# TensorE takes features, queries and sums of every second pair in the reverse order, and loads a register ahead of the turned logits

**Profile.** The page is one execution under the profiler, slowest core; times in us unless marked ns, Lnnn a source line. Parts: engine busy times, 40 slices in busy tenths (PEclk is TensorE's granted clock), DMA queues, the critical chain, the costliest instruction groups (busy, mean ns, idle before and its releaser), DMA issues. The chain is left out here.

```text
span 2382.1 us, 52883 instructions
## 1 busy us (share of the span) xinstructions
PE 1963.8 (82%) x9157; PEld 1203.4 (51%) x9158; DVE 1674.9 (70%) x2842; ACT 1362.0 (57%) x4886; POOL 1220.3 (51%) x1259
## 2 busy tenths in 40 slices
PE   5959999999999995687999999999999501499994
PEld 2435555555555553334555555555555301466663
DVE  7848888888888883685888888888888456622221
ACT  1318787888787884122887888787888401121110
POOL 4345565656565561453655556565665053045553
PEclk9979999999999996798999999999999555599997
DMA  5578888888888884466888888888888476123333
GB/s 160 160 177 252 254 253 253 250 258 251 252 255 253 249 257 132 120 174 206 255 248 250 252 254 252 252 254 246 256 251 255 147 204 191 39 50 57 55 55 85
DMA packets 346598, 480.96 MB, mean 202 GB/s; under 512 B 65992, under 2 KB 279697, under 8 KB 346484
## 3 DMA queue, kind: packets, MB, share of 16 engines
q0 software_dynamic: 87648, 238.07, 37.7%
q1 hardware_dynamic: 258900, 242.35, 32.9%
HBM read 402.70 MB, written 97.79 MB: 210 GB/s over the span
## 5 line engine op out<-in xcount | busy, mean ns | idle before, releaser
L827 POOL DMA_INDIRECT e_work<-kv_table,e_si x880 | 895.5, 1018 | 647.4 <-PE e_ps_s L874 422.0
L846 PE MATMUL e_ps_e<-e_we,e_ft 112*128 112x256 f32 x3520 | 885.4, 395 | 42.0 <-DMA e_ft<-in_ft 40.7
L925 ACT ACTIVATE e_work<-e_work 128x64 f32<-128x64 f32 x3520 | 888.4, 335 | 11.4
L846 PEld LDWEIGHTS e_ps_e<-e_we,e_ft 112*128 112x128 f32 x3520 | 638.3, 191 | 257.1 <-issue 174.0
L982 DVE TENSOR_TENSOR e_work<-e_work,e_ps_e 128x1024 f32<-128x1024 f32 x440 | 535.2, 1216 | 33.4 <-PE e_ps_e L846 16.7
L993 DVE TENSOR_TENSOR e_prod<-e_work,e_ps_q 128x512 f32<-128x512 f32 x440 | 301.8, 686 | 166.7 <-issue 117.8
L859 PE MATMUL e_ps_q<-q,e_hotT 64*128 x880 | 306.1, 428 | 71.5 <-issue 70.2
L943 ACT COPY e_q_odd<-q 64x256 f32 x440 | 176.9, 402 | 244.3 <-issue 185.7
L874 PE MATMUL e_ps_s<-e_work,e_seg 128*64 128x264 f32 x1760 | 298.9, 419 | 12.1 <-issue 12.1
L862 PE MATMUL e_ps_q<-e_q_odd,e_hotT 64*128 64x256 f32 x880 | 306.6, 428 | 0.0
L1000 DVE TENSOR_REDUCE e_lg<-e_prod 128x8 f32<-128x512 f32 x440 | 299.9, 682 | 3.0
(11 more groups left out here) (260 smaller groups left out, 1677.3 us busy)
## 6 DMA issues: line engine op xcount, KB each, us to landing
e_ft<-in_ft SPq DMA_DIRECT2D x880, 112.0 KB, 3.5
partials<-e_res SPq DMA_DIRECT2D x440, 132.0 KB
e_drow<-local_dst SPq DMA_DIRECT2D x176, 80.0 KB
e_work<-kv_table,e_si POOLq DMA_INDIRECT x880
kv_table<-first_outs SPq DMA_DIRECT2D x25, 256.0 KB
skip<-skip_table SPq DMA_DIRECT2D x2, 3200.0 KB, 15.0
kv_table<-middle_outs SPq DMA_DIRECT2D x25, 256.0 KB
w<-in_w1x SPq DMA_DIRECT2D x8, 512.0 KB
```

The costliest lines, as they stand in the source:

```text
L827: nc.gpsimd.indirect_dma_start(work[:, par, i, p, KAT:SLOT], None, tables["kv"], bass.IndirectOffsetOnAxis(si[:, par, g:g + 1], 0), bounds ...
L846: mm = nc.tensor.matmul(ps_e[:, pair_slot(par, p), i], ft[:, par, i, p, c], we[:, c], start=(c == 0), stop=(c == 1))
L925: mul = nc.scalar.activation(row[:, h * HW:h * HW + C], row[:, VAT + h * C:VAT + (h + 1) * C], ACT.Copy, scale=row[:, h * HW + C:(h + 1) * ...
```

**Old kernel.**

| | before |
|---|---|
| median of 3 runs | 2386.46 us |
| profiled execution, its own time | 2384.22 us |
| span of its records | 2382.1 us |
| mean granted TensorE clock (share of full) | 0.916 |
| TensorE matmul (PE) busy | 1963.8 us, 82% |
| VectorE (DVE) busy | 1674.9 us, 70% |
| ScalarE (ACT) busy | 1362.0 us, 57% |
| GpSimd (POOL) busy | 1220.3 us, 51% |
| DMA, mean over the span | 202 GB/s |

**Computes.**

```
e = edge_attr @ We                       # features
kj, vj = k[src] + e, v[src] + e          # gathered rows joined with features
logits = sum(q[dst] * kj) / 8            # per head, 4 heads of 64
m  = segment_max(logits, dst)
ex = exp(logits - m[dst])
a  = ex / segment_sum(ex, dst)           # the division comes later
agg = segment_sum(vj * a, dst)           # sums
```

**Modification.** For pairs of PSUM slot 0 the order on TensorE stays features, queries, sums; for pairs of slot 1 it becomes sums, queries, features, so that equal kinds of two neighbouring pairs meet. The window register is loaded outside `queries`: for a slot 0 pair its own between features and queries, and that of the next, slot 1 pair between queries and sums. The turning of the logits stands behind that load in even stages, and behind the features in odd ones; the turning back of the maxima moves behind the first features or sums of a stage. In even stages VectorE takes the first product ahead of the two scans.

```diff
-            def queries(u, par, p):
+            def queries(u, par, p, window):
                 pair = u * PAIRS + p
-                window = window_of(te, u, 0, p)
...
-                    queries(0, 0, 0)
-                if has_c:
-                    turn_maxima(u)
+                    queries(0, 0, 0, window_of(te, 0, 0, 0))
+                window = window_ahead(u, 0, has_a) if par == 1 else None
                 for p in range(PAIRS):
-                    if has_a and p + 2 < PAIRS:
-                        features(u, par, half2, p + 2)
-                    elif has_a and not is_last(u):
-                        features(u + 1, 1 - par, half2 + par, p + 2 - PAIRS)
-                    if has_a and p + 1 < PAIRS:
-                        queries(u, par, p + 1)
-                    elif has_a:
-                        turn_logits(u, par)
-                        if not is_last(u):
-                            queries(u + 1, 1 - par, 0)
-                    if has_c and p:
-                        sums(u - 1, 1 - par, p - 1)
-                    elif has_c and not early(u, 2):
-                        sums(u - 2, par, PAIRS - 1)
+                    if pair_slot(par, p) == 0:
+                        features_ahead(u, par, half2, p, has_a)
+                        window = window_ahead(u, p, has_a)
+                        if has_a and p + 1 == PAIRS:
+                            turn_logits(u, par)
+                        if has_c and p == 0:
+                            turn_maxima(u)
+                        queries_ahead(u, par, p, has_a, window)
+                        if p + 1 < PAIRS:
+                            window = window_ahead(u, p + 1, has_a)
+                        sums_behind(u, par, p, has_c)
+                    else:
+                        sums_behind(u, par, p, has_c)
+                        if has_c and p == 0:
+                            turn_maxima(u)
+                        queries_ahead(u, par, p, has_a, window)
+                        features_ahead(u, par, half2, p, has_a)
+                        if has_a and p + 1 == PAIRS:
+                            turn_logits(u, par)
+
+            def window_ahead(u, p, has_a):
+                if has_a and p + 1 < PAIRS:
+                    return window_of(te, u, 0, p + 1)
+                if has_a and not is_last(u):
+                    return window_of(te, u + 1, 0, 0)
...
@@ VectorE @@
                     join(u, par, half2, 0)
+                if has_a and par == 0:
+                    product(u, par, 0)
                 if has_c:
                     scan(u, False)
                     scan(u, True)
-                if has_a:
+                if has_a and par == 1:
                     product(u, par, 0)
```

More of the change, by code:

```diff
@@ new lines, in window_ahead, with features_ahead @@
+            def window_ahead(u, p, has_a):
[3 more added lines that the diff above has]
+                    return window_of(te, u + 1, 0, 0)
+            def features_ahead(u, par, half2, p, has_a):
+                if has_a and p + 2 < PAIRS:
+                    features(u, par, half2, p + 2)
+                elif has_a and not is_last(u):
+                    features(u + 1, 1 - par, half2 + par, p + 2 - PAIRS)
@@ L915, in _, with queries_ahead, sums_behind @@
+            def queries_ahead(u, par, p, has_a, window):
+                if has_a and p + 1 < PAIRS:
+                    queries(u, par, p + 1, window)
+                elif has_a and not is_last(u):
+                    queries(u + 1, 1 - par, 0, window)
+            def sums_behind(u, par, p, has_c):
+                if has_c and p:
+                    sums(u - 1, 1 - par, p - 1)
+                elif has_c and not early(u, 2):
+                    sums(u - 2, par, PAIRS - 1)
             stages(te, stage)
```

**Effect.** New time over old: 1.0043, so close to no change.

The changed kernel took 2394.15 us (median of 6 runs), the kernel before, over six runs too, 2385.53 us: a ratio of 1.0043, with a 95% interval of 1.0031 to 1.0055. So it became slower by 0.4%. The profiled execution took 2393.18 us, its records span 2391.0 us, 8.9 us more than before.

A forecast was written before the change was run, and what follows sets the result against it. The prediction took TensorE to bound the edge passes. About 67 us from the register load and 20 to 40 us from fewer switches made about 95 us, less some 20 us for new waits: 2311 us, between 2262 and 2372.

The forecast's parts named there:

- In the edge passes TensorE sets the pace: Edge passes: TensorE, busy 190.36 of 200 us against VectorE's 170.89 and ScalarE's 163.10, was taken to bound the stages.
- The register load: TensorE, between turned logits and next queries: loading the window register before the wait saves 0.77 us a stage, about 67 us.
- Fewer switches between kinds of work: TensorE, neighbouring pairs: features meet features and sums meet sums, saving one switch per pair, 20 to 40 us over 440 pairs.
- New waits should take back some 20 us: Little room on VectorE and DMA, and one PSUM buffer for unevenly spaced queries, cost some 20 us of the gain.
- The strongest way to the other side: Two register loads in a slot 0 pair stall TensorE 0.5 us in 220 pairs: 110 us, near 2405 us; slower 0.13.

**Why the prediction was wrong.**

The prediction said faster, 2311 us, with 0.80 for that side; the kernel became slower by 0.4%, from 2385.53 to 2394.15 us. **The main cause has two parts: SyncE's stream of DMA issues, about 17.1 us a stage without a pause, already bounded the edge passes, so TensorE's saving had no effect; and in every second stage the reversed order puts the sums of a half's first pair ahead of their weighing, a wait of about 1.4 us, which costs the small rest.** With the register load ahead of the turned logits as the only change, the kernel took 2379.5 us against 2381.4 for the kernel before on the same chips, ratio 0.9988. With that load moved and three DMA issues a stage taken off SyncE it took 2326.2 us, and with the three issues taken off the kernel before alone, 2367.9 us, against 2382.0 for the kernel before on the same chips. With the pair that has this wait put back into its old order, all else as changed, the kernel took 2381.7 us, ratio 1.0000: the loss was gone, and no gain came.

- **"In the edge passes TensorE sets the pace."** This is the step that failed. It was read from 190.36 us of TensorE busy in 200, against less on VectorE, ScalarE and the DMA engines. That comparison leaves out SyncE, for which the page has no busy row. Its timeline of issues repeats over two stages after 34.14 us in the kernel before and 34.16 us in the changed one, 17.1 us a stage (the prediction took 16.9 from 24 turns in 400 us, which give 16.7). TensorE had been slowed to SyncE's rate in the kernel before: its own stall behind the turned logits filled time it would have waited anyway. It stood close behind, though: with three issues fewer on SyncE alone, 34 steady stages fell only from 17.07 to 16.87 us in the mean, so a gain needed both limits lifted. The Trainium skill ("DMA: Bandwidth & Descriptors", Issuing engines are not separate DMA queues) says that issuing from several engines only saves the sequencer's time to start a DMA, "which is usually small relative to the DMA itself". The trace disagrees with the second half here: 18 issues a stage, with the register operations between them, fill all of 17.1 us, while the transfers that SyncE issues take 0.38 of the DMA engines' time (300 to 700 us of the kernel before).
- **The register load: 0.77 us a stage, 67 us in all.** The mechanism on TensorE was right: idle time before the queries fell from 18.4 to 6.8 us in 400. With the load moved alone it fell to 3.7, and 14.6 us came up before the features, as a wait for their DMA. Only with fewer issues on SyncE did the load show in time: 41.7 us, the difference of 2367.9 and 2326.2, and not 67.
- **Fewer switches between kinds of work: 20 to 40 us.** The size on TensorE was about right: 16 features that meet take 3.65 us from their start to the next queries (667.06 to 670.71 us in the trace after), against two times 1.92 to 1.93 before. That is 0.2 us for two pairs, or some 42 us over 440 pairs, and TensorE's busy time over the whole run fell by 45.7 us (1963.8 to 1918.1). It went the same way as the load's gain.
- **"New waits should take back some 20 us."** They took more on TensorE: the idle time before the sums went from 0.0 to 27.5 us in 400, 19.6 of it until ScalarE has weighed, so some 100 us over the two passes of about 740 us each (an estimate by that share). I looked at the queries' single buffer and didn't follow the chain from turned logits over scans, turned-back maxima, exponentials and weighing to the first sums, which in even stages now stand one pair's queries and one pair's sums behind the maxima, without features between. Little of it showed in time, since SyncE's bound hid it as it hid the gains. With three issues fewer on SyncE the changed kernel took 2399.4 us, 73 us more than the 2326.2 of the kernel with the load alone moved and the same fewer issues; so with SyncE relieved in this way the reversed order did not pay either. Part of the 73 us may be the stores, which then wait for a later pair.
- **The strongest way to the other side: two register loads in one slot 0 pair, 0.5 us each time.** Not what happened. Of the places where a load stands between queries and sums, the trace shows a stall of some 0.3 us only at the one behind the turned-back maxima. The side was right and the cause another; that its 2405 us lies near the measured 2394 is chance.

Why it became slower and not just the same: SyncE stores the sums, so late sums can stop the very engine that sets the pace. These are its waits for the copied sums over the whole run, before, after, and with that one pair put back into its old order (engine, line, waited for: us, times, longest):

```profile
SPq L783 <- ACT e_res L935: 46.4, 25, 3.4
...
SPq L780 <- ACT e_res L935: 6.9, 3, 3.0
```

```profile
SPq L783 <- ACT e_res L962: 56.7, 30, 3.7
...
SPq L780 <- ACT e_res L962: 7.4, 4, 2.2
```

```profile
SPq L783 <- ACT e_res L966: 50.0, 27, 3.4
...
SPq L780 <- ACT e_res L966: 3.7, 2, 1.8
```

The totals are 53.3, 64.1 and 53.7 us: 10.8 us more after the change, and with the pair put back about the old value again, as the time is. In the steady stages SyncE's rhythm hides nearly all of the 1.4 us: from 300 to 860 us it waits 0.0 us before and 2.4 after. Most of the rest lies at the two ends of the passes. In the first 150 to 160 us of the two passes SyncE waits 4.2 us before, 10.4 after and 8.0 with the pair put back; in their last 60 to 70 us it waits 48.3, 51.3 and 45.7. So the equal totals are not simply one wait taken away. That the order of this pair makes the kernel slower is shown by putting it back; that it does so through SyncE's waits, and how the 8.9 us divide between start, middle and end of the passes, was only read from the traces.

**What to carry to other kernels.**

Before a saving on the busiest compute engine is counted, look at the engine that issues the DMAs: write down when one and the same issue recurs, and whether its stream has gaps. An engine at 95% can be following another one that has no row in the table of busy times. When an order of work is reversed for fewer switches, follow the longest chain across the stage's border to the first piece of work that depends on it; here 1.4 us in every second stage outweighed what meeting neighbours saved on TensorE, some 1.0 us in two stages. And two limits that lie close together show what they are worth only when both are lifted: the load moved gave 2 us alone, the fewer issues 14, both together 56.

**What the runs showed of the hardware.**

A drop of TensorE's clock cost nothing in the kernel before and went with stages 1.0 and 1.5 us longer in the changed one. Before, behind a pause of TensorE, the granted clock was 0.50 from 600 to 602 us, the lower level of 1.2 GHz, yet the two stages around kept SyncE's rhythm (index loads at 583.03, 599.87 and 617.16, that is 16.84 and 17.29 us). After, TensorE waited 1.46 us for the weighing ahead of 506.77 us, and the clock was granted at 0.50 from 509 to 512 us; that stage took 18.25 us (501.16 to 519.41) and a second such one 18.75 (536.25 to 555.00), where undisturbed ones in their places take 17.29. A likely reading is that TensorE's reserve against SyncE hid the drop before, and that the new waits had used it up; no run tests it.

A feature load of 112 KB takes SyncE about 1.1 us to issue with its register load, and a store of 132 KB about 0.56, the five of them 2.77 us. Three issues fewer for each of 88 halves gave 14 us alone and 56 us together with the load moved on TensorE (2381.95, the kernel before on those chips, to 2326.23 us).
